# Scaling the second FFN product by ScalarE and adding it by GpSimd, in place of one VectorE instruction

## The chip, the cores and the metric

The kernel runs on one core of one Trainium2 chip. Its time is the device time of one execution in microseconds, taken as the median of several runs. Five engines work beside each other, each through its own instruction queue: TensorE (PE in the profile), VectorE (DVE), ScalarE (ACT), GpSimd (POOL) and SyncE (SP), which here only issues transfers. They wait for each other by semaphores.

## The reference

One layer on x of 4 x 2048 x 512 in float32: cross attention with 16 heads against a context of 154 rows, then a feed-forward network with quantised weights and a depthwise convolution over time. Cut to what matters:

```python
x = x + xattn(layernorm(x), ctx, ctx, Wq, bq, Wk, bk, Wv, bv, Wo, bo)
# ffn(layernorm(x)):
h = bit_linear(x_norm, w1)               # 512 -> 2048, int8 rows, ternary weights
h = silu(depthwise_conv1d(h, conv_w, conv_b))
x = x + bit_linear(h, w2)                # 2048 -> 512
```

`bit_linear` scales each row to 127 over its largest value, rounds it, and multiplies by the ternary weights; the product is scaled back by a factor per row. The last line is what the change is about: the product of `w2`, times a factor per row, added to the residual x.

## The kernel before

The 8192 rows of x are cut into 16 blocks of 512 rows (NB = 16, four to a batch), and each block into 4 tiles of 128 rows (TT = 4), so that one bank of PSUM, 128 x 512 in float32, holds a tile. The work runs in slots, s from -1 to 17. A slot works on up to four blocks at once: block s + 1 gets its first normalisation, its queries and their score maxima (`do_q`), block s its attention (`do_a`), block s - 1 the first FFN product, convolution and SiLU (`do_f`), and block s - 2 the second FFN product and the residual (`do_m`). The order of instructions on each engine is written out by hand in the function `slot` of each engine.

A slot has two halves. In the first, a loop over the 16 tiles of the hidden layer, TensorE multiplies (`mm1`), VectorE dequantises (`dequant`, L1345) and applies the middle tap (`taps`, L1420), ScalarE applies the first tap and the exponentials of the attention, and GpSimd the last tap (L571, L573). VectorE also takes the statistics of the next x there (`norm1_part`, L1318): its first waits for x to have been loaded (`x_in`), and stands between the hidden tiles 2 and 3. In the second half come the projections, the maxima of SiLU, the second normalisation, the second FFN product (`mm2`), the scaling of the hidden tiles by GpSimd (L576) and the score maxima of the next block (`maximum`, L1505).

The second product of a block fills four banks of PSUM, one for each tile of rows (`ybank`). VectorE takes each bank away with one instruction (`result`, L1552): bank times the factor `s2` per row, plus x in the ring `xr`, back into `xr`. It counts this on `out_ok`. TensorE waits on `out_ok` where it uses a bank again, and SyncE where it stores the rows (`store_rows`, L442).

`xr` is a ring of four blocks. Block s + 2 is loaded in slot s + 1 into the place from which block s - 2 was stored in slot s. So SyncE waits at the head of a slot for all stores of the slot before (`stored`, L450) and then issues the load (L454, shown at L393, where its function stands).

ScalarE writes the normalised x into the buffer `xn` in the first half of a slot (`normalise1`), TensorE turns it, and the low parts of the attention's output (`al`) use the same buffer until the output projection is done (`op_ok`). From there until the next slot's `normalise1` it is empty.

## Time and profile before

| | us |
|---|---|
| median of 3 runs | 1737.54 |
| lowest and highest run | 1737.44, 1740.79 |
| the profiled execution | 1740.04 |
| its span, first to last instruction | 1738.3 |

| engine | busy us | share of the span |
|---|---|---|
| TensorE | 1558.2 | 90% |
| VectorE | 1433.3 | 82% |
| ScalarE | 1028.6 | 59% |
| GpSimd | 937.3 | 54% |

Busy time is the time in which an engine ran an instruction. It is an average over stages: an engine that is busy for 54% of the span may still be the one that the others wait for in one stage. The chain that ended last is followed back from the last instruction to what released each step; "issue" in it is time in which the engine waited for nothing that the profile shows. The 64 instructions of L1552 take 740 ns each in the median.

### The profile page before, as it was taken

How to read it: one execution, taken by the hardware profiler on the slowest of the kernel's cores; microseconds unless marked ns; L12 is line 12 of the kernel's file. 1: busy time of each engine (PE TensorE's matmuls, PEld its weight loads, DVE VectorE, ACT ScalarE, POOL GpSimd, SP SyncE). 2: the span in 40 equal slices, each digit the busy share in tenths (PEclk: the TensorE clock that was granted, in tenths of full speed). 3: DMA queues.
4: the chain of work that ended last, by engine and by line, in shares of the span. 5: the costliest groups of instructions: out<-in, count | busy, mean ns of one | idle time of the engine just before them, and what ended most of it. 6: DMA issues, size and time to landing. Idle time of an engine off the chain costs nothing.

```text
span 1738.3 us, 24605 instructions
## 1 busy us (share of the span) xinstructions
PE 1558.2 (90%) x9198; PEld 909.3 (52%) x9198; DVE 1433.3 (82%) x2217; ACT 1028.6 (59%) x1851; POOL 937.3 (54%) x774
## 2 busy tenths in 40 slices
PE   5978789799999999999999999999999999998875
PEld 3437446364646464555546464646555554646322
DVE  4485579789797979797988989797979798997887
ACT  3203138393948576675839393857667584939362
POOL 3000017475656484766747565757476675757453
PEclk9975879799999999999999999999999999999887
DMA  5551020202121030303130201103130303020000
GB/s 151 161 141 34 0 62 1 61 1 62 33 42 60 1 86 1 86 1 90 19 86 1 61 26 35 52 5 85 19 86 1 86 1 86 1 62 1 27 20 31
DMA packets 77558, 80.99 MB, mean 47 GB/s; under 512 B 29248, under 2 KB 55104, under 8 KB 76927
## 3 DMA queue, kind: packets, MB, share of 16 engines
q1 hardware_dynamic: 77439, 79.43, 16.9%
q8 instruction: 72, 1.18, 0.3%
q14 instruction: 47, 0.39, 0.1%
HBM read 34.55 MB, written 19.42 MB: 31 GB/s over the span
## 4 chain that ended last, share of the span: by engine, by line
DVE 38%; issue 22%; PE 16%; ACT 12%; POOL 10%; DMA 1%; SPq 0%; DVEq 0%; ACTq 0%; POOLq 0%
DVE negm L1505 9%; DVE h L1420 8%; POOL h L573 5%; ACT hqb L1022 5%; DVE gall L1345 5%; ACT pexp L1064 4%; POOL gall L571 4%; PE ps L598 3%; DVE qhl L1466 2%; PE ps L742 2%; PE ps L748 2%; DVE hl L1462 2%; DVE xr L1552 1%; PE ps L918 1%; DVE nw L1304 1%
## 5 line engine op out<-in xcount | busy, mean ns | idle before, releaser
L571 POOL TENSOR_TENSOR gall<-gall,cw 128x512 f32<-128x512 f32 x235 | 251.3, 1069 | 257.8 <-DVE h L1420 257.8
L573 POOL TENSOR_TENSOR h<-h,gall 128x512 f32<-128x512 f32 x235 | 329.9, 1404 | 18.4
L576 POOL TENSOR_TENSOR h<-h,r 128x512 f32<-128x512 f32 x240 | 306.4, 1324 | 43.9 <-DVE qb L1545 28.1
L1420 DVE SCALAR_TENSOR_TENSOR h<-gall,cw,h 128x512 f32<-128x512 f32 x256 | 258.6, 1015 | 63.6 <-ACT h L1083 63.6
L742 PEld LDWEIGHTS ps<-va,pexp 128*128 128x128 f32 x2048 | 268.4, 197 | 30.0 <-issue 10.9
L748 PE MATMUL ps<-xqT,w1T 128*128 128x512 f16 x1024 | 260.7, 383 | 17.9 <-DVE gall L1345 17.2
L1345 DVE SCALAR_TENSOR_TENSOR gall<-ps,bias,srow 128x512 f32<-128x512 f32 x256 | 190.1, 743 | 103.9 <-PE ps L748 79.1
L742 PE MATMUL ps<-va,pexp 128*128 128x33 f32 x2048 | 265.6, 275 | 0.0
L918 PE MATMUL ps<-w2T,hqb 128*128 128x512 fp8e4 x960 | 242.5, 381 | 0.0
L1022 ACT ACTIVATE hqb<-h 128x512 f16<-128x512 f32 x256 | 156.0, 669 | 126.0 <-PE ps L918 120.6
L1083 ACT ACTIVATE h<-gall,cb,cw 128x512 f32<-128x512 f32 x256 | 221.7, 866 | 8.5
L1064 ACT ACTIVATE pexp<-ps 128x512 f32<-128x512 f32 x320 | 178.9, 586 | 65.5 <-PE ps L719 28.9
L1505 DVE TENSOR_REDUCE negm<-ps 128x4 f16<-128x616 f32 x256 | 188.7, 789 | 7.8 <-PE ps L856 5.3
L580 POOL TENSOR_TENSOR nw<-nw,mhalf 128x4 f32<-128x4 f32 x16 | 16.3, 1016 | 331.4 <-DVE nw L1520 331.4
L598 PE MATMUL ps<-hl,WqT 128*128 128x512 f16 x768 | 173.2, 383 | 19.9 <-DVE hl L1462 19.9
L835 PE MATMUL ps<-WoT,pexp 128*128 128x512 f16 x512 | 164.7, 383 | 5.3 <-DVE xn L1483 4.3
L1088 ACT ACTIVATE h<-h 128x512 f32<-128x512 f32 x256 | 156.5, 675 | 21.8 <-POOL h L573 21.6
L853 PE MATMUL ps<-kB,qhl 128*128 128x308 f16 x512 | 123.7, 318 | 33.8 <-DVE qhl L1466 23.3
L748 PEld LDWEIGHTS ps<-xqT,w1T 128*128 128x128 fp8e4 x1024 | 99.3, 111 | 102.5 <-DVE gall L1345 29.5
L1022 ACT ACTIVATE r<-ps 128x512 f32<-128x512 f32 x16 | 9.6, 598 | 218.7 <-PE ps L900 218.7
L918 PEld LDWEIGHTS ps<-w2T,hqb 128*128 128x128 f16 x960 | 89.3, 98 | 90.1 <-issue 15.9
L598 PEld LDWEIGHTS ps<-hl,WqT 128*128 128x128 f16 x768 | 74.7, 99 | 112.2 <-issue 28.1
(216 smaller groups left out, 2359.4 us busy)
## 6 DMA issues: line engine op xcount, KB each, us to landing
qs<-qhl SPq DMA_DIRECT2D x192, 128.0 KB, 2.6
xr<-in_x SPq DMA_DIRECT2D x16, 1024.0 KB, 5.6
out<-xr SPq DMA_DIRECT2D x64, 256.0 KB
h<-in_L_ffn_w SPq DMA_DIRECT2D x8, 1024.0 KB, 8.4
kst<-kh_scratch SPq DMA_DIRECT2D x32, 38.5 KB
h<-in_L_xattn_Wk SPq DMA_DIRECT2D x1, 1024.0 KB, 5.7
xr<-in_ctx SPq DMA_DIRECT2D x1, 1024.0 KB
h<-in_L_xattn_Wv SPq DMA_DIRECT2D x1, 1024.0 KB, 10.6
```

Of the source, the lines that this page charges most:

```text
L571: gp.tensor_tensor(right, right, cw[:, c, 2:3].to_broadcast([P, TB]), ALU.mult).then_inc(c2m_ok, 1)
L573: gp.tensor_tensor(hc(c), hc(c), right, ALU.add).then_inc(c2p_ok, 1)
L576: gp.tensor_tensor(hc(c), hc(c), r2[:], ALU.mult).then_inc(u_ok, 1)
L598: r = mm(bank, a, b_, start=i == 0, stop=i == n - 1, **kw)
L742: r = mm(o, pr[:, t * P:(t + 1) * P], rhs, start=j == 0 and t % 2 == 0, stop=j == J, skip_group_check=True)
L748: r = mm(F[(c + 1) % 2], w1T[:, k, c * P:(c + 1) * P], xqT[:, k, :], start=k == 0, stop=k == KT - 1)
L918: r = mm(bank, hq(c)[:, i * P:(i + 1) * P], w2T[:, c, :], start=False, stop=c == CT - 1)
L1022: return nc.scalar.activation(o, i, ACT.Copy, **kw)
L1064: nc.scalar.activation(pexp[:, i % 3, :], A[i % 2], ACT.Exp, scale=1.0 / QS).then_inc(e_ok, 1)
L1345: ve.scalar_tensor_tensor(out=g[:, c % 4, 1:TB + 1], in0=F[(c + 1) % 2], scalar=bias1[:, c:c + 1], in1=srow[:], op0=ALU.add, op1=ALU.mult) ...
L1420: ve.scalar_tensor_tensor(out=hc(c), in0=g[:, c % 4, 1:TB + 1], scalar=cw[:, c, 1:2], in1=hc(c), op0=ALU.mult, op1=ALU.add).then_inc(c1_ok, 1)
L1505: ve.tensor_reduce(negm[:, i, k * J:(k + 1) * J].rearrange("p (b e) -> p b e", b=2), banks, AX.X, ALU.max, negate=True).then_inc(mx_ok, 1)
```

## The change

For slots 2 to 14 (`by_adds(s)`) the single VectorE instruction is replaced by two. ScalarE copies the bank, scaled by the factor per row, into `xn` (`y_scaled`, counted on `ys_ok`); the first of the four copies stands before its copy of the row scales (`r2_copy`), the other three behind its quantisation of x. GpSimd then adds `xn` to `xr` (`add`, counted on `add_ok`). The first of its four additions stands ahead of its 16 scalings, the others behind the 5th, 9th and 13th. TensorE waits on `ys_ok` where it waited on `out_ok`. ScalarE's next `normalise1` waits until the four additions have read `xn`. SyncE stores three of the four row blocks where it stored all four, and the fourth behind the transfer of the turned maxima (`negmT`). Slots 15 to 17 keep VectorE's instruction, with new counts on `out_ok`.

```diff
+        def by_adds(s):
+            return 2 <= s < NB - 1
@@ SyncE
-                def store_rows():
-                    for i in range(TT):
-                        sp.wait_ge(out_ok, at(s, 4, i + 1 - 8))
+                def store_rows(rows=range(TT)):
+                    for i in rows:
+                        if by_adds(s):
+                            sp.wait_ge(add_ok, at(s, 4, i + 1 - 8))
+                        else:
+                            sp.wait_ge(out_ok, at(s, 4, i + 1 - 4 * (NB - 1)))
                         sp.dma_start(of[bass.ds((s - 2) * TB + i * P, P), :], xr[:, (m + 2) % 4, i, :]).then_inc(stored, 16)
...
                 if do_m and do_a:
-                    store_rows()
+                    store_rows(range(TT - 1 if by_adds(s) else TT))
                 if do_q:
                     sp.wait_ge(mtc, at(s, 1, 2))
                     sp.dma_start(qs[3 * HD:3 * HD + 1, :, :], negmT[:]).then_inc(m_in, 16)
+                if by_adds(s):
+                    store_rows((TT - 1,))
@@ GpSimd
+                def add(i):
+                    pool.wait_ge(ys_ok, at(s, 4, i + 1 - 8))
+                    gp.tensor_tensor(xr[:, (m + 2) % 4, i, :], xr[:, (m + 2) % 4, i, :], xn[:, i, :], ALU.add).then_inc(add_ok, 1)
+
+                if by_adds(s):
+                    add(0)
                 if do_f:
                     pool.wait_ge(r2c, at(s, 1, 0))
-                    scaled(SCALE.pool(s))
+                    if by_adds(s):
+                        scaled(range(0, 5))
+                        add(1)
+                        scaled(range(5, 9))
+                        add(2)
+                        scaled(range(9, 13))
+                        add(3)
+                        scaled(range(13, CT))
+                    else:
+                        scaled(SCALE.pool(s))
@@ TensorE: the same in turn_xq (4 - 8) and mm2 (2 - 8)
                         if do_m and s != NB - 1:
-                            pe.wait_ge(out_ok, at(s, 4, 3 - 8))
+                            pe.wait_ge(ys_ok, at(s, 4, 3 - 8))
@@ ScalarE
+                def y_scaled(i):
+                    if i == 0:
+                        act.wait_ge(op_ok, at(s, TT, TT))
+                    act.wait_ge(y_ok, at(s, TT, i + 1 - 2 * TT))
+                    copy(xn[:, i, :], ybank(s, i), scale=s2[:, m % 2, i:i + 1]).then_inc(ys_ok, 1)
...
+                    if first == 0 and by_adds(s - 1):
+                        act.wait_ge(add_ok, at(s, 4, -8))
...
+                if by_adds(s):
+                    y_scaled(0)
                 if do_f:
                     r2_copy()
...
+                if by_adds(s):
+                    for i in range(1, TT):
+                        y_scaled(i)
@@ VectorE: the same at result(1)
-                if do_a and do_m:
+                if do_a and do_m and not by_adds(s):
                     result(0)
...
-                    if do_a and do_m and s != NB - 1 and n in (5, 13):
-                        result(2 + n // 13)
```

The next two pairs show how the instructions stand. A row gives the line, the instruction, what it writes and reads, and the semaphores that it waits for; the lines of the changed kernel are some 10 to 40 higher. First SyncE's queue at the end of slot 6 and the head of slot 7, before:

```order
L477 DMA fx_scratch<-xr 2x512 [waits x2_ok]
L478 DMA fx_scratch<-xr 1x512
L442 DMA out<-xr 128x512 [waits out_ok] x4
L484 DMA qs<-negmT 1x16x512 [waits mtc]
L393 DMA xr<-in_x 128x4x512 [waits stored]
L473 DMA qs<-qhl 32x4x512 [waits s_ok,ql_ok,qh_ok]
L473 DMA qs<-qhl 32x4x512 x11
```

and after:

```order
L486 DMA fx_scratch<-xr 2x512 [waits x2_ok]
L487 DMA fx_scratch<-xr 1x512
L451 DMA out<-xr 128x512 [waits add_ok] x3
L493 DMA qs<-negmT 1x16x512 [waits mtc]
L451 DMA out<-xr 128x512 [waits add_ok]
L399 DMA xr<-in_x 128x4x512 [waits stored]
L482 DMA qs<-qhl 32x4x512 [waits s_ok,ql_ok,qh_ok]
L482 DMA qs<-qhl 32x4x512 x11
```

The last of four stores has moved behind the transfer of the maxima and stands just ahead of the load of the next x (`xr<-in_x`), which waits for it; the stores now wait for GpSimd's additions.

Then GpSimd's queue in the second half of such a slot, from the power for the second normalisation (`nw`) to the next slot's first tap, before:

```order
L580 TENSOR_TENSOR nw<-nw,mhalf 128x4 [waits ln2]
L576 TENSOR_TENSOR h<-h,r 128x512 [waits r2c,ln2]
L576 TENSOR_TENSOR h<-h,r 128x512 x15
L571 TENSOR_TENSOR gall<-gall,cw 128x512 [waits c1_ok]
L573 TENSOR_TENSOR h<-h,gall 128x512 [waits c2m_ok]
```

and after:

```order
L591 TENSOR_TENSOR nw<-nw,mhalf 128x4 [waits ln2]
L595 TENSOR_TENSOR xr<-xr,xn 128x512 [waits ys_ok,ln2]
L587 TENSOR_TENSOR h<-h,r 128x512 [waits r2c]
L587 TENSOR_TENSOR h<-h,r 128x512 x4
L595 TENSOR_TENSOR xr<-xr,xn 128x512 [waits ys_ok]
L587 TENSOR_TENSOR h<-h,r 128x512 x4
L595 TENSOR_TENSOR xr<-xr,xn 128x512 [waits ys_ok]
L587 TENSOR_TENSOR h<-h,r 128x512 x4
L595 TENSOR_TENSOR xr<-xr,xn 128x512 [waits ys_ok]
L587 TENSOR_TENSOR h<-h,r 128x512 x3
L582 TENSOR_TENSOR gall<-gall,cw 128x512 [waits c1_ok]
L584 TENSOR_TENSOR h<-h,gall 128x512 [waits c2m_ok]
```

Four additions (`xr<-xr,xn`) stand among the 16 scalings (`h<-h,r`), the last of them behind 13 scalings.

## Rows read from the trace of the kernel before

**Rows 1.** The page: chain that ended last, and a group of part 5.
```profile
DVE 38%; issue 22%; PE 16%; ACT 12%; POOL 10%; DMA 1%; SPq 0%; DVEq 0%; ACTq 0%; POOLq 0%
...
L573 POOL TENSOR_TENSOR h<-h,gall 128x512 f32<-128x512 f32 x235 | 329.9, 1404 | 18.4
```

**Rows 2.** Timeline of GpSimd, slots 5 to 7: start us, us, what [idle before <-releaser].
```profile
699.52 20.06 POOL L576 TENSOR_TENSOR h<-h,r 128x512 f32<-128x512 f32 x16 [1.88 <-DVE qb L1545]
...
789.98 1.02 POOL L580 TENSOR_TENSOR nw<-nw,mhalf 128x4 f32<-128x4 f32 x1 [17.94 <-DVE nw L1520]
792.88 20.06 POOL L576 TENSOR_TENSOR h<-h,r 128x512 f32<-128x512 f32 x16 [1.88 <-DVE qb L1545]
818.17 1.04 POOL L571 TENSOR_TENSOR gall<-gall,cw 128x512 f32<-128x512 f32 x1 [5.23 <-DVE h L1420]
819.29 1.30 POOL L573 TENSOR_TENSOR h<-h,gall 128x512 f32<-128x512 f32 x1
```

**Rows 3.** Timeline of VectorE, end of slot 6.
```profile
790.15 0.74 DVE L1552 SCALAR_TENSOR_TENSOR xr<-ps,s,xr 128x512 f32<-128x512 f32 x1
...
795.34 0.74 DVE L1552 SCALAR_TENSOR_TENSOR xr<-ps,s,xr 128x512 f32<-128x512 f32 x1
796.03 3.62 DVE L1505 TENSOR_REDUCE negm<-ps 128x4 f16<-128x616 f32 x5
...
800.23 5.73 DVE L1505 TENSOR_REDUCE negm<-ps 128x4 f16<-128x616 f32 x8
805.88 0.74 DVE L1552 SCALAR_TENSOR_TENSOR xr<-ps,s,xr 128x512 f32<-128x512 f32 x1
```

**Rows 4.** Timeline of VectorE, first half of slot 7.
```profile
817.34 0.75 DVE L1420 SCALAR_TENSOR_TENSOR h<-gall,cw,h 128x512 f32<-128x512 f32 x1 [1.29 <-ACT h L1083]
818.01 0.69 DVE L1318 BATCH_NORM_STATS2 st<-xr 128x6 f32<-128x512 f32 x1
...
831.37 0.74 DVE L1345 SCALAR_TENSOR_TENSOR gall<-ps,bias,srow 128x512 f32<-128x512 f32 x1
```

**Rows 5.** Waits of VectorE (total us, times, longest), 818.2 to 831.3 and 913.5 to 926.7.
```profile
DVE h L1420 <- ACT h L1083: 2.3, 3, 1.1
...
DVE h L1420 <- ACT h L1083: 2.1, 3, 0.9
```

**Rows 6.** Timeline of TensorE, end of slot 6.
```profile
795.57 0.43 PE L853 MATMUL ps<-kB,qhl 128*128 128x308 f16 x2 [0.38 <-DVE qhl L1466]
...
799.47 0.43 PE L853 MATMUL ps<-kB,qhl 128*128 128x308 f16 x2
```

**Rows 7.** Timeline of ScalarE, end of slot 6.
```profile
789.20 0.60 ACT L1022 ACTIVATE r<-ps 128x512 f32<-128x512 f32 x1 [14.14 <-PE ps L900]
...
804.81 2.37 ACT L1022 ACTIVATE hqb<-h 128x512 f16<-128x512 f32 x4 [8.59 <-PE ps L918]
807.08 2.08 ACT L1022 ACTIVATE xqT<-ps 128x512 f16<-128x512 f16 x4
809.22 0.59 ACT L1022 ACTIVATE negmT<-ps 16x512 f16<-16x512 f16 x1
```

**Rows 8.** Timeline of SyncE's queue, head of slot 7.
```profile
810.45 0.58 SPq L393 DMA_DIRECT2D xr<-in_x  x1
```

**Rows 9.** Line L393's landings, SyncE's last wait, VectorE's and SyncE's last rows.
```profile
DMA to landing us min/median/max: 5.3/5.6/6.3
...
SPq L73 <- DMA out<-xr: 1.8, 1, 1.8
...
1732.98 2.72 DVE L1552 SCALAR_TENSOR_TENSOR xr<-ps,s,xr 128x512 f32<-128x512 f32 x4 [5.10 <-PE ps L1002]
...
1733.76 2.31 SPq L501 DMA_DIRECT2D out<-xr  x4
```

**Rows 10.** Timeline of GpSimd and VectorE around a masked slot.
```profile
886.26 20.06 POOL L576 TENSOR_TENSOR h<-h,r 128x512 f32<-128x512 f32 x16 [1.88 <-DVE qb L1545]
...
913.35 0.69 DVE L1318 BATCH_NORM_STATS2 st<-xr 128x6 f32<-128x512 f32 x1
```

More of the change, by code:

```diff
@@ L322, in build @@
         out_ok = sem("out_ok")
+        ys_ok = sem("ys_ok")
+        add_ok = sem("add_ok")
         stored = sem("stored")
@@ L499, in slot @@
                     for i in range(TT):
-                        sp.wait_ge(out_ok, at(s, 4, i + 1 - 8))
+                        sp.wait_ge(out_ok, at(s, 4, i + 1 - 4 * (NB - 1)))
                         sp.dma_start(of[(s - 2) * TB + i * P:(s - 2) * TB + (i + 1) * P, :],
@@ L871, in turn_xq @@
                         if k == 2 and do_m and s != NB - 1:
-                            pe.wait_ge(out_ok, at(s, 4, 4 - 8))
+                            pe.wait_ge(ys_ok, at(s, 4, 4 - 8))
                         bank = xq_half(k)
@@ L912, in mm2 @@
                             else:
-                                pe.wait_ge(out_ok, at(s, 4, 2 - 8))
+                                pe.wait_ge(ys_ok, at(s, 4, 2 - 8))
                         elif s == NB and i >= 2:
-                            pe.wait_ge(out_ok, at(s, 4, i - 1 - 8))
+                            pe.wait_ge(out_ok, at(s, 4, i - 1 - 4 * (NB - 1)))
                         mm(bank, negh[0:1, :], csum2[:], start=True, stop=False)
@@ L995, in slot @@
                 if s == NB + 1:
-                    pe.wait_ge(out_ok, at(s, 4, 4 - 12))
+                    pe.wait_ge(out_ok, at(s, 4, 4 - 4 * NB))
                     for i in range(TT):
@@ L1626, in slot @@
                         q_low(k)
-                if do_a and do_m:
+                if do_a and do_m and not by_adds(s):
                     result(1)
```

## The prediction

> **What bounds the kernel now.** I read the page first: the chain that ended last goes through VectorE for 38% of the span, more than through any other engine [rows 1]. A share doesn't price an edit, so I then read one round in order of time, engine by engine. Thirteen rounds (slots 2 to 14) are changed. A usual one lasts 93.4 us: the scaling by GpSimd starts at 699.52 at the end of slot 5 and at 792.88 at the end of slot 6 [rows 2]. I look at the end of slot 6 and the start of slot 7, and ask at each edit which wait ends last.
>
> At the end of a slot VectorE reduces 16 score groups (L1505) at 0.706 us each (8 in 5.65 us), and of its four residual additions (L1552) two stand among them and two ahead of them [rows 3]. In the first half of the next slot VectorE waits three times for ScalarE, 2.3 us together, up to 831.37; behind that it has work until the next slot's end with one short gap, and what comes late there stays late [rows 4, 5].
>
> **Part 1: four VectorE additions go.** They look like 4 x 0.74 us x 13 = 38 us. Few of these are on the path.
> - Addition 0 runs from 790.15 to 790.89, while VectorE waits for GpSimd's power, which ends at 789.98 + 1.02 = 791.00. Worth 0 [rows 2, 3].
> - Addition 1 starts at 795.34 and VectorE goes on at 796.03; the first score product runs from 795.57 to 796.00. Worth 0.03 at most; I take 0 [rows 3, 6].
> - Addition 2 delays the reduction after it to 800.23. Without it VectorE would be ready at 799.57, but TensorE's product for it runs from 799.47 to 799.90. Worth 0.3. TensorE keeps up from there, at 0.70 us a group ((799.47 - 795.57 - 0.42 for the start of a new bank) / 5), so addition 3 is worth its whole 0.7. The reductions would end 1.06 us earlier, at 807.7 in place of 808.8.
>
> In a masked slot (the next slot begins a new batch: ends of slots 3, 7, 11) TensorE has more to do for a group and sets the pace of the first half, so only addition 3 counts, 0.7.
>
> **Part 2: four ScalarE scalings come.** The nearest rows are ScalarE's roundings and copies, 2.37 and 2.08 us for four, so 0.5 to 0.6 each [rows 7]. Scaling 0 fits into the 14 us in which ScalarE idles ahead of its copy of the row scales; 1 and 2 fit into the 8.59 us in which it waits for the last product. Scaling 3 can't: it needs the end of that product, and four roundings, four copies and the turned maxima stand behind it. Before, ScalarE took 804.81 to 809.16 for roundings and copies and sent the maxima at 809.22. Now, with the product done some 0.3 us earlier (addition 2 no longer holds up TensorE), it is 804.5 + 0.57 + 4.35 = 809.4. So the maxima leave about 0.15 us later than before, although VectorE is ready 1.06 us earlier: the gain of part 1 is gone. Where TensorE isn't sped up (masked slots) I take 0.4. Bounds of this term: -1.06 (if ScalarE didn't count) and +0.57 (the whole scaling).
>
> **Part 3: four GpSimd additions come, and the last store waits for them.** Before, GpSimd scaled 16 tiles in 20.06 us (1.254 each) from 792.88, and idled 5.23 us before 818.17. The new additions have the form of L573, 1.30 us on its own; I take 1.28 in a row. GpSimd ends at 792.88 + 20.06 + 4 x 1.28 = 818.1, just in time for 818.17: this alone costs 0. The roundings find their tiles ready, five of them by 792.88 + 1.28 + 5 x 1.254 = 800.4 [rows 2].
>
> What isn't free is the order. The last row block is complete after 13 scalings and 4 additions: 792.88 + 13 x 1.254 + 4 x 1.28 = 814.3, in place of 805.88 + 0.74 = 806.6. SyncE stores it behind the maxima, then waits until the store has landed, and only then issues the load of the next x (L393), as that goes into the buffer just stored. Before, the load went out at 810.45 [rows 8], four us after addition 3. The store's landing: at the kernel's end the last VectorE addition ends at 1732.98 + 2.72 = 1735.70, and SyncE's wait for the store at 1733.76 + 2.31 + 1.8 = 1737.87, so 2.17. The load takes 5.3 to 6.3, median 5.6 [rows 9]. So x is there at 814.3 + 2.15 + 5.6 = 822.05.
>
> VectorE wants x for its statistics (L1318) at 818.01, between dequantisation 2 and 3 of this slot [rows 4]. It will wait 4.05 us. Queued behind the wait are dequantisation 3 and the taps, and TensorE's sixth FFN product waits for the former; TensorE and ScalarE are some microseconds behind VectorE there and have about 1 us in hand. VectorE makes up the 2.3 us in which it waited for ScalarE, since ScalarE's taps are then ready [rows 5]. 1.75 us stay, and nothing behind gives them back.
>
> After a masked slot GpSimd starts at 886.26 and VectorE wants x only at 913.35, 27.1 us later, not 25.1 [rows 10]. x would be there at 907.7 + 7.75 = 915.4, 2.05 late, and VectorE has 2.1 us of idle behind [rows 5]: 0 by this way, and the 0.4 of part 2 stays.
>
> A store of slot s delays the load in slot s + 1, and loads are issued up to slot 14. So 12 loads are delayed: 9 usual ones and 3 behind masked slots. Slot 15 loads nothing; it gets part 2's 0.15, and GpSimd working until VectorE's first tap, 0.3 together.
>
> The page "DMA: Bandwidth & Descriptors" of the Trainium skill (Anatomy of one DMA) gives a transfer a fixed 2.0 us and 436 GB/s on top, measured for transfers issued by GpSimd; as an estimate that is 2.6 us for the store and 4.4 for the load, 7.0 together, and the result would be near 1748 us. The rows have 7.75 for the two, on SyncE's queue, and I go by these.
>
> **The sum.** 9 x 1.75 = 15.8, 3 x 0.4 = 1.2, slot 15 0.3: 17.3 us. The profiled execution took 1740.04 us with a span of 1738.3; the median of the runs is 1737.54, 2.5 below it. The change is added to the median: **1755 us**, 1.0% slower. Bounds of the delay chain: additions at 1.04 (L571, which reads one tile), a store at 1.8 (SyncE's wait alone) and a load of 5.3 leave 0.1 us a slot, near 1740; additions at 1.40 (the mean of L573 [rows 1]) and a load of 6.3 make it 2.9, with 1.2 behind masked slots, near 1768. I take 1.28, as VectorE stands still for two of the four additions.
>
> **Rivals.**
> - *The delay is longer* (0.17): the taps, run without pause after the wait, meet GpSimd's work more than before, or the transfers of the maxima and of the third block come in the way. For: GpSimd's L573 takes 1.30 us alone and 1.40 on average, so the two engines do hinder each other. Against: VectorE and GpSimd met there before, too. With 1.2 us more in each of 12 slots: 14 more, 1769.
> - The page "SBUF — State Buffer" of the Trainium skill (the single rule) lets a VectorE instruction with two SBUF inputs and a GpSimd instruction that reads SBUF exclude each other whole. By that the tap at 817.34, the only such one in GpSimd's added 5.2 us, waits up to 0.75 us, which the wait for x covers except in slot 15.
> - *The load is hidden: not slower* (0.13). Place: VectorE's wait at 818.01. It decides at 820.3: x before that is absorbed by the 2.3 us of idle, so it needs 1.75 us less than my chain. Then part 2's cost stays: 13 x 0.2 = 2.6, 1740; or, if ScalarE's end doesn't bind either, VectorE's gain comes through: 10 x 1.06 + 3 x 0.7 = 12.7 us less, 1725. For: the bounds just reach it. Against: each link would have to be at its shortest.
> - *Half the delay* (0.08): x lands near 821, 0.8 us a slot, 1746.
>
> **Chances.** Forecast (1748 to 1763) 0.62, longer 0.17, half 0.08, hidden 0.13 (0.05 faster by the freed VectorE, 0.08 no change). About 0.2%, 3.5 us, is what can be told from no change here. Faster 0.05, same 0.08, slower 0.87. The range of 1743 to 1770 leaves out most of the hidden case and the far end of the longer one.
>
> **What would show it.** L1318 gets an idle time before it, ended by the load: near 4 us in nine slots and 2 in three. The load goes out some 6 us later than before within the slot. The reductions end 1 us earlier, but the next slot's first exponential doesn't come earlier. GpSimd's idle of 5.2 us is gone. I am wrong if L1318 has no wait, if it has one and the slot is still 93.4 us long, or if ScalarE's first exponential comes over 0.6 us later.

## The result, and the profile after

| | before | after |
|---|---|---|
| median of 4 runs, us | 1739.16 | 1761.94 |
| lowest and highest run | 1737.44, 1743.97 | 1758.11, 1777.02 |
| the profiled execution; its span | 1740.04; 1738.3 | 1758.11; 1756.3 |
| VectorE, ScalarE, GpSimd busy, us | 1433, 1029, 937 | 1400, 1058, 1009 |

The ratio is 1.0143 with an interval of 1.0079 to 1.0206: slower. Between the medians lie 22.8 us, where 17.3 were forecast; 1755 us was 0.4% low, and the sign was right. But the sum behind it was not: the wait that it priced is there and costs about half of what it said, and as much again comes from something that it doesn't name, TensorE's clock. The profiled execution of one experiment, "before with a still later load", was a slow one, 1.0% above the median of its runs, so only its rounds are read and not its time. Every count of rounds below comes from one profiled execution of each kernel.

The page of after: the chain that ended last, and the groups that answer to L573 [rows 1], to VectorE's additions and to GpSimd's scalings (busy, mean ns | idle before, releaser).

```profile
DVE 26%; POOL 24%; issue 20%; PE 19%; ACT 5%; DMA 5%; SPq 0%; DVEq 0%; POOLq 0%; ACTq 0%
...
L584 POOL TENSOR_TENSOR h<-h,gall 128x512 f32<-128x512 f32 x235 | 339.5, 1445 | 18.4
...
L587 POOL TENSOR_TENSOR h<-h,r 128x512 f32<-128x512 f32 x240 | 308.0, 1316 | 19.5 <-ACT r L1048 15.7 <-DVE qb L1585 3.8
```

VectorE's share of the chain fell from 38% to 26%, and yet the kernel is slower; a transfer now has 5% of it. The waits of VectorE in after (total us, times, longest) name that transfer, and the view of its line gives its landing:

```profile
DVE st L1358 <- DMA xr<-in_x: 33.4, 12, 4.1
...
DMA to landing us min/median/max: 5.1/5.4/6.0
```

Now the place that the prediction worked out, end of slot 6 and head of slot 7, engine by engine. GpSimd's power starts at 792.70 in after and at 789.98 in before [rows 2], so 2.72 is taken off to compare. GpSimd in after:

```profile
792.70 1.02 POOL L591 TENSOR_TENSOR nw<-nw,mhalf 128x4 f32<-128x4 f32 x1 [17.94 <-DVE nw L1560]
795.60 1.27 POOL L595 TENSOR_TENSOR xr<-xr,xn 128x512 f32<-128x512 f32 x1 [1.88 <-DVE qb L1585]
796.82 6.29 POOL L587 TENSOR_TENSOR h<-h,r 128x512 f32<-128x512 f32 x5
...
815.52 1.28 POOL L595 TENSOR_TENSOR xr<-xr,xn 128x512 f32<-128x512 f32 x1
816.75 3.82 POOL L587 TENSOR_TENSOR h<-h,r 128x512 f32<-128x512 f32 x3
821.20 1.04 POOL L582 TENSOR_TENSOR gall<-gall,cw 128x512 f32<-128x512 f32 x1 [0.63 <-DVE h L1460]
```

The last addition ends at 816.80, which is 814.1 on before's scale. The idle of 5.23 us [rows 2] is down to 0.63. SyncE's queue in after, the store of the last row block and the load behind it:

```profile
816.83 0.33 SPq L451 DMA_DIRECT2D out<-xr  x1
818.86 0.39 SPq L399 DMA_DIRECT2D xr<-in_x  x1
```

ScalarE in after; its last scaling stands at 807.25, ahead of the four roundings (compare [rows 7]):

```profile
807.25 0.69 ACT L1048 ACTIVATE xn<-ps,s 128x512 f32<-128x512 f32 x1 [5.30 <-PE ps L944]
807.84 2.35 ACT L1048 ACTIVATE hqb<-h 128x512 f16<-128x512 f32 x4
...
811.99 0.57 ACT L1048 ACTIVATE negmT<-ps 16x512 f16<-16x512 f16 x1
```

VectorE in after; the first row of the fence is of the round before, 698.70 to 792.70 (compare [rows 3, 4]). Its additions are gone from the reductions, and the tap at 820.14, which I call tap 0, takes 0.98 us where it took 0.75:

```profile
730.09 0.69 DVE L1358 BATCH_NORM_STATS2 st<-xr 128x6 f32<-128x512 f32 x1 [2.98 <-DMA xr<-in_x]
...
802.65 7.86 DVE L1545 TENSOR_REDUCE negm<-ps 128x4 f16<-128x616 f32 x11 [0.28 <-PE ps L879]
...
820.14 0.98 DVE L1460 SCALAR_TENSOR_TENSOR h<-gall,cw,h 128x512 f32<-128x512 f32 x1 [1.33 <-ACT h L1109]
824.85 0.69 DVE L1358 BATCH_NORM_STATS2 st<-xr 128x6 f32<-128x512 f32 x1 [3.73 <-DMA xr<-in_x]
...
826.11 0.74 DVE L1460 SCALAR_TENSOR_TENSOR h<-gall,cw,h 128x512 f32<-128x512 f32 x1
```

So far it goes as forecast: a late addition, a late store, a late load, a wait of VectorE. What the forecast doesn't have is seen when the time is cut into rounds, from one power of GpSimd to the next. Round 7, say, is the 792.70 to 887.5 that holds slot 7 (the expectations below call it slot 7). Lengths in us, with the mean granted clock of TensorE where it isn't 1.00:

| round | 3 | 4 masked | 5 | 6 | 7 | 8 masked | 9 | 10 | 11 | 12 masked | 13 | 14 |
|---|---|---|---|---|---|---|---|---|---|---|---|---|
| after | 94.35 | 102.35 (.93) | 94.16 | 94.00 | 94.77 | 95.74 | 95.05 | 99.24 (.93) | 94.00 | 95.64 | 98.98 (.95) | 93.95 |

In before a usual round is 93.4 and a masked one 95.3. The windows of after show round 10, round 11, and the fall of the clock inside round 10 (window, length, busy us of PE, PEld, DVE, ACT, POOL, granted clock, DMA share, GB/s):

```profile
1078.30:1177.50 99.20, 93.74 (x530) 55.99 (x528) 79.58 (x127) 65.31 (x117) 64.09 (x52) 0.93 0.14 38
1177.50:1271.50 94.00, 87.77 (x530) 51.96 (x529) 78.67 (x127) 64.77 (x117) 65.19 (x52) 1.00 0.21 50
1098.00:1102.00 4.00, 2.78 (x15) 1.08 (x13) 1.50 (x2) 3.03 (x6) 4.00 (x4) 1.00 0.03 8
...
1106.00:1110.00 4.00, 4.00 (x18) 2.66 (x19) 0.84 (x2) 2.75 (x6) 2.44 (x3) 0.50 0.69 249
1110.00:1114.00 4.00, 4.00 (x16) 2.51 (x15) 2.53 (x4) 2.66 (x5) 1.87 (x2) 0.50 0.00 0
...
1118.00:1122.00 4.00, 4.00 (x33) 3.12 (x31) 2.52 (x4) 3.93 (x9) 1.97 (x3) 1.00 0.02 4
```

Both rounds have the same 530 matmuls; in round 10 they take 6 us more, as TensorE runs from about 1102.5 to 1116 at half of the granted clock, 1.2 GHz in place of 2.4. Ahead of that stands a stretch in which TensorE was busy for 2.78 of 4 us. The clock falls so in rounds 4, 10 and 13, for 13.7, 13.7 and 10.2 us. The Trainium skill, page "TensorE: Matmul & The Clock Gate", Part 1, has the same two levels in its table, 1.2 and 2.4 GHz; the trace agrees, with 0.50 and 1.00.

The budget of the spans, 1756.3 - 1738.3 = 18.0 us:
- usual rounds, those with a fall taken at 94.0: 8.0; masked rounds, against 95.34 in before, 0.40, 0.40 and 0.33, together 1.1; the last changed round, 15: 0.4. Together 9.5, the steady loss.
- three falls: 102.35 - 95.74 = 6.6, 99.24 - 94.0 = 5.2, 98.98 - 94.0 = 5.0: 16.8.
- the other way: round 0, whose code is unchanged, 5.5 shorter in after (its mean clock 0.85 against 0.75), a short fall in round 3 of before 1.4, the end of the program 1.5: 8.4.

That makes 17.9. The parts of a round with a fall are an estimate: in round 13 x came later than in round 6, so of its 5.0 some 1.2 belong to the wait.

TensorE's rows at the head of slot 7 show what differs ahead of a fall: the end of its first FFN product that is done ahead, then the first attention score. In after, with the start of the next projection (856.90) as the last row:

```profile
810.57 0.39 PE L889 MATMUL ps<-identh,negm 128*16 128x128 f16 x4 [0.75 <-DVE negm L1545]
...
812.18 1.95 PE L774 MATMUL ps<-xqT,w1T 128*128 128x512 f16 x8
814.89 0.59 PE L743 MATMUL ps<-qs,kst 97*128 97x512 f16 x2 [0.76 <-DMA qs<-negmT]
815.96 0.39 PE L743 MATMUL ps<-qs,kst 97*128 97x512 f16 x1 [0.47 <-ACT pexp L1090]
...
856.90 3.40 PE L624 MATMUL ps<-hl,WqT 128*128 128x512 f16 x15 [1.88 <-DVE hl L1502]
```

In before:

```profile
806.68 0.40 PE L875 MATMUL ps<-identh,osb 128*128 128x128 f16 x4 [0.22 <-DVE xr L1552]
807.38 0.44 PE L853 MATMUL ps<-kB,qhl 128*128 128x308 f16 x2 [0.31 <-DVE negm L1505]
...
808.79 0.39 PE L863 MATMUL ps<-identh,negm 128*16 128x128 f16 x4 [0.75 <-DVE negm L1505]
...
810.11 1.89 PE L748 MATMUL ps<-xqT,w1T 128*128 128x512 f16 x8
812.12 0.59 PE L717 MATMUL ps<-qs,kst 97*128 97x512 f16 x2
813.19 0.39 PE L717 MATMUL ps<-qs,kst 97*128 97x512 f16 x1 [0.47 <-ACT pexp L1064]
```

The score starts at the same point (814.89 - 2.72 = 812.17 against 812.12). But TensorE gets there earlier, as VectorE's additions no longer hold up its turns and score maps (0.22 and 0.31 us of idle in the first two rows of before), and stands for 0.76 us until the turned maxima have landed. Before, there was no pause at that place; both have the next one, 0.47 for the exponential. Both also have a pause of 0.75 us some 4 us ahead of the score, for VectorE's last reduction, and one of 1.3 us (before) or up to 1.9 (after) some 63 us into the round. No fall followed the latter in any trace; behind the former stands the short one in round 3 of before. So length alone doesn't make a fall; what after has more of is a second pause of 0.75 us close behind the first. The first theory for the falls, argued from this, is that they follow pauses of TensorE that are longer than before: the one ahead of the first score, and the one that VectorE's wait for x causes some 32 us into the round. The rival is that they come from elsewhere: from GpSimd's additions, or from the wait for x alone.

### The profile page after: what moved, and what is told of

It is laid out like the page before. It is cut to its first block, busy times and chain, and to the rows that moved or that the text cites. A ratio compares the mean times of both kernels' runs of the same rounds, so it can differ in the third digit from the quotient of the medians.

```text
span 1756.3 us, 24682 instructions
## 1 busy us (share of the span) xinstructions
PE 1562.1 (89%) x9198; PEld 917.6 (52%) x9198; DVE 1400.1 (80%) x2165; ACT 1058.3 (60%) x1903; POOL 1009.3 (57%) x826
## 4 chain that ended last, share of the span: by engine, by line
DVE 26%; POOL 24%; issue 20%; PE 19%; ACT 5%; DMA 5%; SPq 0%; DVEq 0%; POOLq 0%; ACTq 0%
POOL h L584 8%; POOL h L587 7%; DVE h L1460 7%; POOL gall L582 6%; DVE gall L1385 5%; PE ps L768 4%; PE ps L624 3%; DMA xr<-in_x 2%; PE ps L944 2%; POOL xr L595 2%; PE ps L774 2%; ACT hqb L1048 2%; DVE hl L1502 2%; DVE negm L1545 2%; PE ps L879 1%
## 5 line engine op out<-in xcount | busy, mean ns | idle before, releaser
L584 POOL TENSOR_TENSOR h<-h,gall 128x512 f32<-128x512 f32 x235 | 339.5, 1445 | 18.4
L774 PE MATMUL ps<-xqT,w1T 128*128 128x512 f16 x1024 | 267.2, 390 | 26.6 <-DVE gall L1385 24.5
L1048 ACT ACTIVATE xn<-ps,s 128x512 f32<-128x512 f32 x52 | 35.3, 679 | 276.0 <-PE ps L944 276.0
```

The lines of the kernel that those rows point to most:

```text
L584: gp.tensor_tensor(hc(c), hc(c), right, ALU.add).then_inc(c2p_ok, 1)
L774: r = mm(F[(c + 1) % 2], w1T[:, k, c * P:(c + 1) * P], xqT[:, k, :], start=k == 0, stop=k == KT - 1)
L1048: return nc.scalar.activation(o, i, ACT.Copy, **kw)
```

## The experiments

Each is timed beside the kernel before on the same chip, and ratios are to that. "Pause" without more is TensorE's ahead of its first attention score; it comes some 21 us into a usual round, the middle one some 49 us into it. In the expectations of the first four runs theory A is the late load and B the added work of GpSimd and ScalarE; in the later ones C is falls of the clock behind TensorE's pauses, and D is that the added work brings the clock down.

**The fourth addition directly behind the third.** It is the kernel after with the last row block complete four scalings earlier.

```diff
@@ GpSimd
                         add(2)
-                        scaled(range(9, 13))
                         add(3)
-                        scaled(range(13, CT))
+                        scaled(range(9, CT))
```

> The changed kernel with one edit: GpSimd's fourth addition stands directly behind the third (after 9 scalings) and not behind 4 more; the work is the same. Theory A (late load): the last row block is complete 5.0 us earlier, 809.1 where it was 814.1 by the clock of slot 6 before, its store goes out right behind the maxima, near 810.4, and x lands near 817.9, when VectorE wants it. L1358's wait (33.4 us over 12 slots) falls under 3 us, a usual slot is back at 93.4 us, and the clock doesn't fall in steady slots: 1737 to 1742 us. Theory B (it is GpSimd's and ScalarE's added work, or their meeting VectorE in SBUF, that costs): GpSimd's sum of work is unchanged, so 1755 us and more stay, and falls of the clock come as before.

Measured: 1764.24 us, 1.0142 (1.0121 to 1.0164). The wait for x and the first score of round 10:

```profile
DVE st L1357 <- DMA xr<-in_x: 4.1, 5, 1.3
...
1103.55 0.59 PE L742 MATMUL ps<-qs,kst 97*128 97x512 f16 x2 [0.76 <-DMA qs<-negmT]
```

The wait went from 33.4 us to 4.1, and usual rounds without a fall from 94.0 to 93.68; the kernel is no faster. Four rounds have a fall now, and round 15 one too. The pause of 0.76 is still there, and the middle pause grew from 0.94 to between 1.15 and 1.46. So the wait for x isn't what makes the kernel slow: taking it away is worth 0.32 us a round, and the expectation, which let it be the whole, missed. The 0.32 us that a round is still longer than before are then those of ScalarE's tail and of tap 0 (0.08 and 0.24, by the kernel without additions below).

**Before with a late load.** VectorE's additions stay; the last store goes behind the turned maxima and GpSimd's 16th scaling.

```diff
+                late = 2 <= s < NB - 1
-                    store_rows()
+                    store_rows(range(TT - 1 if late else TT))
...
+                if late:
+                    sp.wait_ge(u_ok, SCALE.done(s, CT - 1))
+                    store_rows((TT - 1,))
```

> The kernel before with one edit: in slots 2 to 14 SyncE sends the last row block behind the maxima and waits for GpSimd's 16th scaling first, so that only the load of x is late. No addition, no scaling by ScalarE. x lands at 812.9 + 2.05 + 5.3 = 820.3 by the clock of slot 6, 2.3 us after VectorE wants it. Theory A: VectorE waits 2.3 us in nine slots and about 0.3 in three, and the idle behind takes it up: a usual slot stays 93.4 to 93.5 us; if the pause alone makes the clock fall, single slots have stretches at half clock and are 5 to 7 us longer, so 1738 to 1755 us. Theory B: nothing but the transfers has changed, 1737 to 1741 us and no fall of the clock.

Measured: 1740.80 us, 1.0014 (0.9998 to 1.0030). Waits of VectorE:

```profile
DVE st L1322 <- DMA xr<-in_x: 25.3, 10, 3.2
```

Usual rounds without a fall are 93.1 to 93.9, 93.5 on average, with waits of 2.4 to 3.2 us: they cost under 0.2 us a round, as VectorE absorbs nearly all of them. Two rounds of 96.57 us have a fall: round 10, behind a middle pause of 1.64 us, and masked round 4, a short one.

**Before with a still later load.** As the last, with a second store of the same rows and a wait for it ahead of the load.

```diff
+                    sp.wait_ge(stored, 64 * (s - 1))
+                    sp.dma_start(again_d[:, :], xr[:, (m + 2) % 4, TT - 1, :]).then_inc(again, 16)
+                    sp.wait_ge(again, 16 * (s - 1))
```

> As the last one, and SyncE besides waits for the store, writes the same row block once more to a scratch tensor, and waits for that before it issues the load: x lands 2.05 us later still, at 822.35, 4.3 us after VectorE wants it in nine slots and 2.3 us in three. Theory A: of 4.3 us some 2.7 are taken up (the wait of 3.36 us in the changed kernel left 0.65), so 1.6 us in each of nine slots and 0 to 0.3 in three, 15 us: 1753 us without a fall of the clock, and up to 1770 with three or four falls of 5 us. Theory B: 1737 to 1741 us, the same as before.

Measured: 1786.52 us, 1.0245 (1.0209 to 1.0281), above the 1770 that was expected at most. Waits of VectorE, and TensorE's pause in round 11:

```profile
DVE st L1328 <- DMA xr<-in_x: 50.0, 12, 5.2
...
1238.23 1.04 PE L758 MATMUL ps<-xqT,w1T 128*128 128x512 f16 x4 [1.46 <-DVE gall L1355]
```

In round 10, which has no fall, the wait is 3.9 us and the round 94.72, 1.36 us longer than before: VectorE absorbs 2.5 of it. So the prediction's way of pricing a wait (its length less what VectorE makes up) holds where the wait is as long as it thought. In seven usual rounds the wait makes TensorE pause for 1.46 to 2.13 us, and in all seven the clock falls right behind it; in the two with pauses of 0.82 and 0.88 it doesn't fall there. So a late x can take the clock away too (the kernel's other three runs have mean clocks of 0.927 to 0.944, against 0.948 to 0.958 before), and in after it did so once: in round 13 TensorE paused 1.35 us for it, the longest of its kind there (the next, 1.24 in round 9, had no fall).

**The statistics two tiles later** in after, so that x may be late. The edit acts in every slot, and GpSimd's power and the end of the statistics move back by one tile.

```diff
-                    if do_q and 2 <= c < 2 + TT:
-                        norm1_part(c - 2)
+                    if do_q and 4 <= c < 4 + TT:
+                        norm1_part(c - 4)
```

> The changed kernel with one edit: VectorE takes the four statistics of x at the hidden tiles 4 to 7 and not 2 to 5 (the power on GpSimd one tile later). The load is as late as in the changed kernel, only nobody waits for it. Theory A: L1358's wait is gone, a usual slot is 93.3 to 93.6 us, TensorE doesn't pause there and the clock stays up: 1737 to 1743 us. Theory B: 1755 us and more, as in the changed kernel.

Measured: 1789.44 us, 1.0288 (1.0270 to 1.0306), 27 us slower than after. The wait for x is gone. TensorE in round 10:

```profile
1123.27 0.59 PE L743 MATMUL ps<-qs,kst 97*128 97x512 f16 x2 [1.15 <-DMA qs<-negmT]
```

The pause is 1.08 to 1.28 in three rounds, the middle one 1.60 to 1.63, and nine of twelve rounds have a fall. This missed by nearly 50 us, in the wrong direction, and is the second kernel without the wait for x and with the loss. Some of that loss is the edit's own: round 2, which has no additions yet, already has a middle pause of 1.41 us with a fall behind it, where after has 0.95 and none.

**No additions on GpSimd.** The output lacks the second FFN product; the stores wait for ScalarE's scalings, and ScalarE no longer waits for the additions.

```diff
-                    pool.wait_ge(ys_ok, at(s, 4, i + 1 - 8))
-                    gp.tensor_tensor(xr[...], xr[...], xn[:, i, :], ALU.add).then_inc(add_ok, 1)
+                    pass
```

> The changed kernel without GpSimd's additions (the second FFN product isn't added to the output); the stores wait for ScalarE's scalings, so the load goes out early. Theory C: ScalarE's tail and VectorE's freed place are the same as in the changed kernel, so TensorE has its pause of 0.75 us ahead of the first score and the clock falls in some slots: usual slots without a fall 93.4 to 93.7 us, 1752 to 1766 us. Theory D, if it is GpSimd's work: 1737 to 1742 us without falls.

Measured: 1764.97 us, 1.0147 (1.0117 to 1.0178): the whole loss without the additions. VectorE's tap 0 in round 6 and TensorE's first score in round 10:

```profile
721.72 0.75 DVE L1457 SCALAR_TENSOR_TENSOR h<-gall,cw,h 128x512 f32<-128x512 f32 x1 [1.28 <-ACT h L1108]
...
1098.71 0.59 PE L742 MATMUL ps<-qs,kst 97*128 97x512 f16 x2 [0.76 <-DMA qs<-negmT]
```

The pause is there, with falls right behind it in three usual rounds. A usual round without a fall is 93.44, so GpSimd's additions cost 0.24 us a round in the first experiment's kernel (93.68): with them, tap 0 runs beside a scaling of GpSimd and takes 0.98 us (VectorE's fence above), without them 0.75.

**More work for VectorE.** The first experiment's kernel with two maxima that nobody reads (0.68 us each) among the reductions, where the additions stood.

```diff
+                    if by_adds(s) and n in (5, 13):
+                        k = 2 * s + n // 13
+                        ve.tensor_reduce(fill[:, k:k + 1], xr[:, m, 0, :], AX.X, ALU.max)
```

> The run before with the fourth addition early, and one edit: VectorE gets two instructions with no use (a maximum over 128x512 in SBUF, 0.6 us each) among the score reductions, where two of its additions stood. Theory C (falls of the clock): with its additions gone VectorE lets TensorE through the reductions 1 us earlier, TensorE then stands still 0.75 us ahead of the first attention score, which waits for the maxima's transfer (0 to 0.13 us before), and after this longer pause the clock falls to half in some slots. The fillers bring TensorE's pauses of 0.22 and 0.31 us back and take most of the pause of 0.75 us away: no fall near 24 us behind GpSimd's power, usual slots 93.6 to 94.1 us, 1741 to 1748 us although VectorE does more. Theory D (GpSimd and ScalarE do more, and this brings the clock down): falls as before, and the time stays at 1760 to 1768 us.

Measured: 1747.88 us, 1.0059 (1.0033 to 1.0084), 16 us faster than the same kernel without the useless work. TensorE in round 10:

```profile
1094.27 0.59 PE L743 MATMUL ps<-qs,kst 97*128 97x512 f16 x2 [0.48 <-DMA qs<-negmT]
```

The pause is 0.28 shorter, a usual round without a fall is as long as before (93.70 against 93.68), and of the four falls in rounds 3 to 14, two behind this pause and two behind the middle one, none is left; a masked round has one now. The steady work grew and the rounds kept their length, so the gain is the falls. It isn't a test of one pause alone, though: the middle pause is back from 1.15 to 1.46 to 1.02 as well, and the useless work makes a new pause of 0.64 us ahead of the reductions.

**The last bank by VectorE.** ScalarE and GpSimd take banks 0 to 2; VectorE's `result(3)` stands where it stood, and all stores go ahead of the maxima.

```diff
@@ VectorE
+                    if by_adds(s) and n == 13:
+                        result(3)
@@ SyncE
-                    store_rows(range(TT - 1 if by_adds(s) else TT))
+                    store_rows((0, 1, 3, 2) if by_adds(s) else range(TT))
```

> The changed kernel, but the fourth bank is taken by VectorE as before, and ScalarE and GpSimd do only the first three; the stores go out in the order 0, 1, 3, 2, all ahead of the maxima. ScalarE has nothing added behind the last product, the load of x is on time, and the reductions end about 0.35 us earlier. Theory C: the maxima leave 0.3 to 0.4 us earlier, TensorE's pause ahead of the first score stays near 0.1 to 0.3 us, and the clock keeps up: usual slots 93.0 to 93.2 us, 1732 to 1738 us. Theory D: three quarters of the added work are there, so falls of the clock come, 1750 us or more.

Measured: 1737.37 us, 0.9988 (0.9969 to 1.0007): 25 us faster than after, not to be told from before. TensorE in round 10:

```profile
1086.20 0.59 PE L741 MATMUL ps<-qs,kst 97*128 97x512 f16 x2
1087.26 0.39 PE L741 MATMUL ps<-qs,kst 97*128 97x512 f16 x1 [0.47 <-ACT pexp L1088]
```

No pause ahead of the first score, no fall, and a usual round of 93.12, which is 0.24 less than before: three additions off VectorE are worth that much, when nothing is put on ScalarE's tail.

**One scaling alone.** Before, with one ScalarE copy that nobody reads (0.63 us) ahead of the roundings.

```diff
+                if 2 <= s < NB - 1:
+                    act.wait_ge(y_ok, at(s, TT, -TT))
+                    copy(xn[:, 3, :], xr[:, m, 3, :])
```

> The kernel before with one ScalarE copy of 128x512 (0.6 us, its result isn't used) put behind the last product of the second FFN matmul and ahead of the four roundings, in slots 2 to 14; VectorE, GpSimd and the transfers stay. It has the place of scaling 3 of the changed kernel. Theory C: the maxima and the first score come 0.5 to 0.6 us later, TensorE's work ahead of them comes 0 to 0.4 later, so its pause ahead of the score is 0.3 to 0.7 us; a usual slot is 93.8 to 94.0 us, and falls of the clock come in few slots: 1744 to 1760 us. If the falls need VectorE's freed place (part 1) and not ScalarE's tail: no falls, 1744 to 1747 us.

Measured: 1742.62 us, 1.0041 (1.0026 to 1.0056), a little under both ranges that were expected. TensorE in round 10:

```profile
1093.79 0.59 PE L717 MATMUL ps<-qs,kst 97*128 97x512 f16 x2 [0.37 <-DMA qs<-negmT]
```

**VectorE's relief alone.** Before without additions 2 and 3 of VectorE (those rows lack the product).

```diff
-                        result(2 + n // 13)
+                        dve.wait_ge(y_ok, at(s, TT, (2 + n // 13) + 1 - 2 * TT))
+                        ve.memset(tick2[...], 0.0).then_inc(out_ok, 1)
```

> The kernel before without VectorE's additions 2 and 3 in slots 2 to 14 (their rows lack the second FFN product; a memset of 128x1 gives the signal), nothing in their place. It is part 1 alone, which I priced as a gain of 1.06 us a slot at most. Theory C: the reductions end 1 us earlier, the first score only 0.3 us, since ScalarE's tail and the maxima's transfer set it; TensorE's pause ahead of it grows to 0.6 to 0.8 us. A usual slot without a fall is 93.0 to 93.2 us, but the clock falls in some slots, so 1740 to 1760 us: less work and not faster. If the pause doesn't matter: 1733 to 1736 us.

Measured: 1734.27 us, 0.9985 (0.9967 to 1.0003). The 1740 to 1760 of theory C missed, and the time is the one given for "the pause doesn't matter"; the pause stayed shorter than the 0.6 to 0.8 us that the theory worked with. TensorE in round 10:

```profile
1087.18 0.59 PE L718 MATMUL ps<-qs,kst 97*128 97x512 f16 x2 [0.50 <-DMA qs<-negmT]
```

The two halves of the pause: ScalarE's scaling makes the maxima late, 0.37 (up to 0.41; usual rounds 93.63, no fall); VectorE's relief makes TensorE early, 0.50 (usual rounds 92.78, one fall, in a masked round of 101.72). In the usual rounds each alone is harmless; together they make about 0.75.

**Roundings behind the maxima.** The first experiment's kernel with two of ScalarE's four early roundings moved behind its copy of the row scales, so that the maxima leave early again; then with one of them.

```diff
-                    for c in range(EARLY if do_a else CT):
+                    for c in range((2 if by_adds(s) else EARLY) if do_a else CT):
...
+                if by_adds(s):
+                    for c in range(2, EARLY):
+                        rounded(c)
```

> The kernel with the fourth addition early, and two of the four roundings of ScalarE moved from ahead of the turned maxima to behind the copy of the row factors (srow). The maxima leave about 1 us earlier, when VectorE is ready. Theory C: TensorE's pause ahead of the first score goes from 0.75 us to nearly nothing, the clock doesn't fall there, and a usual slot is 93.0 to 93.5 us, limited by ScalarE's work up to the first exponential: 1732 to 1745 us. Theory D: falls as before, 1755 us or more.

Measured: 1795.38 us, 1.0316 (1.0285 to 1.0346). TensorE in round 10:

```profile
1119.55 0.59 PE L742 MATMUL ps<-qs,kst 97*128 97x512 f16 x2
1121.43 0.39 PE L742 MATMUL ps<-qs,kst 97*128 97x512 f16 x1 [1.28 <-ACT pexp L1089]
```

The first pause is gone and the second, for the exponential, is 1.28: ScalarE now does the two roundings ahead of it. Seven of nine usual rounds fall right there. With one rounding moved (3 for 2 in the diff):

> The changed kernel with the fourth addition early, and one of ScalarE's four roundings (not two, as in the run that came out at 1795 us) moved behind the copy of the row factors. All the added work of the change is there. Theory C: the maxima leave 0.4 to 0.5 us earlier, so TensorE's pause ahead of the first score goes from 0.75 to 0.3 to 0.5 us, and the one behind it, for the first exponential, stays near 0.5 to 0.7 us, since ScalarE is just ready. In 54 usual slots with a first pause of 0.5 us or less no fall was seen there, so none here or one in a masked slot: usual slots 93.1 to 93.4 us, 1731 to 1742 us. If the second pause grows past 0.75 us, falls come again: 1745 us and more. Theory D (added work brings the clock down): 1758 us or more.

Measured: 1767.11 us, 1.0177 (1.0151 to 1.0204). TensorE in rounds 6 and 9:

```profile
721.04 0.59 PE L742 MATMUL ps<-qs,kst 97*128 97x512 f16 x2 [1.45 <-DMA qs<-negmT]
...
1012.51 0.59 PE L742 MATMUL ps<-qs,kst 97*128 97x512 f16 x2 [0.56 <-DMA qs<-negmT]
```

The usual pause is down to 0.56, and two usual rounds fell behind it (one of them round 6, with 1.45). But the middle pause is 1.59 to 1.66 here, and four rounds fell behind that. Both forecasts missed, as they looked at one pause and not at those that the move makes elsewhere.

**All together**, usual rounds, the clock right behind the longest pause at the first score or first exponential:

| pause, us | kernels | rounds | with a fall there |
|---|---|---|---|
| up to 0.51 | before, late load, filler, last bank, one scaling, relief alone | 54 | 0 |
| 0.54 to 0.58 | one rounding moved | 8 | 1 |
| 0.74 to 0.78 | after, early addition, later statistics, no additions | 33 | 10 |
| 1.08 to 1.45 | later statistics, roundings moved | 13 | 11 |

Masked rounds don't follow this order: 1 fall in 12 behind pauses of 0.85 to 0.90, 2 in 9 behind 0.62 to 0.72, and none in the 3 with 1.03. For the middle pause it is none behind pauses of up to 1.03, some behind 1.15 to 1.46, and most behind 1.59 to 1.66. That the pauses at these two places bring the falls in usual rounds is what the filler, the last bank and the moved roundings show, where pauses were shortened or lengthened and the falls went with them; that GpSimd's additions or the wait for x bring them is refuted by the kernels without. The pauses of 0.75 and 1.3 to 1.9 us that nearly every round has elsewhere show that a pause's length is not the whole condition, and not every equal pause at one place is followed by a fall; what decides stays open. Open too is why the middle pause is longer in the first experiment's kernel (1.15 to 1.46) than without the additions (mostly 0.95 to 1.01), and longer still with one rounding moved.

## Why the prediction was right in its time, and where its steps were wrong

**Part 1, the freed VectorE: right where it looked.** The reductions end at 810.51 - 2.72 = 807.8; 807.7 was said. To the whole round it is worth less than the 1.06 us, even with nothing put on ScalarE: 93.36 - 92.78 = 0.58. Left out was what the same 1 us does for TensorE. The rows that show it were there (its product at 799.47 beside addition 2 [rows 3, 6]), and were read only for VectorE.

**Part 2, ScalarE's tail: right in kind, too large.** The maxima leave at 811.99 - 2.72 = 809.3, 0.05 later than before, where 0.15 was taken; per usual round it is 0.08 (93.44 without the additions against 93.36). The masked rounds' 0.4 was measured as 0.33 to 0.40.

**Part 3, the late load: the chain is right link by link, the price is not.** Last row block complete 814.1 (said 814.3); from store to load 2.03 (2.15); x there 824.85 - 2.72 = 822.1 (822.05); VectorE waits 3.73 (4.05). In this round 1.4 us stay (94.77 - 93.4), not far from 1.75. The step that failed is "9 x 1.75": slot 7 isn't a usual slot. There four more transfers are issued right behind the load, which lands in 5.99 us; in the usual round 6 it goes out at 724.83 and is there at 730.09, in 5.26, and the wait is 2.98. The median landing of 5.6 [rows 9] was 0.3 too long for a usual round, and each tenth counts once the slack is used up.

How much VectorE makes up was sized too small as well. Count x's lateness from the power: before, the first statistic stands 818.01 - 789.98 = 28.03 us behind it [rows 2, 4]. The usual rounds of after without a fall:

| round | 3 | 5 | 6 | 7 | 9 | 11 | 14 |
|---|---|---|---|---|---|---|---|
| x later than that by, us | 3.71 | 3.51 | 3.36 | 4.12 | 4.41 | 3.37 | 3.30 |
| round longer than 93.36 by, us | 0.99 | 0.80 | 0.64 | 1.41 | 1.69 | 0.64 | 0.59 |

The difference is 2.71 to 2.73 in every column, and so it is in the eight such rounds of "before with a late load" and in the one of "still later load" (where it is under 2.72 the round is even shorter than 93.36, which stays open). So 2.72 us are made up where 2.3 was said: a round costs 3.36 - 2.72 = 0.64 in place of 4.05 - 2.3 = 1.75. Where this term has 15.8 us the usual rounds lost 8.0 in all. In masked rounds VectorE waits 0.9 to 1.1 us (said 2.05), and this costs nothing, as was said: without the wait they are as long (95.7 in the first experiment).

**Tap 0 beside GpSimd: covered, as the prediction had it.** It is 0.98 long in place of 0.75 [rows 4], and where x isn't late that costs 0.24 a round. In after VectorE stands still for 3 to 4 us behind it until x lands, and the table leaves nothing for tap 0 or for ScalarE's tail. The page "SBUF — State Buffer" of the Trainium skill (the single rule) has the two instructions exclude each other; the trace agrees. GpSimd's scaling beside tap 0 ends at 816.75 + 3.82 = 820.57 and tap 0 at 821.12, 0.55 later. So it is wherever in after a tap of VectorE starts while a GpSimd instruction on a 128x512 tile still has 0.2 us or more to go: 167 times, and each time the tap ends 0.54 to 0.57 us behind the other. The longest such, GpSimd's row first:

```profile
253.33 1.29 POOL L584 TENSOR_TENSOR h<-h,gall 128x512 f32<-128x512 f32 x1
...
253.35 1.82 DVE L1460 SCALAR_TENSOR_TENSOR h<-gall,cw,h 128x512 f32<-128x512 f32 x1
```

It ends at 255.17, behind 254.62, and is 1.07 us longer than its usual 0.75. Tap 0 loses only 0.23, as it starts near that scaling's end; the prediction's "up to 0.75" is not the bound, since such a tap can lose more.

**The two prices from a page.** As to the page "DMA: Bandwidth & Descriptors" of the Trainium skill (Anatomy of one DMA), the estimate from its figures of 7.0 us for both transfers is nearer than the 7.75 of the rows: the usual round has 2.03 + 5.26 = 7.3. The 2.6 for the store is too high, the 4.4 for the load too low.

**The sum.** The steady terms are 9.5 us where 17.3 was said. That 1755 came near the 1758 of the profiled run is luck: it rests on two misses of about the same size, 7.8 us too much for the wait, and nothing for TensorE's clock, which took 16.8, with 8.4 of chance and unchanged code the other way. None of the sentences under "I am wrong if" would have caught this, as none asked for TensorE's clock. "The delay is longer" (1769) is refuted too, though runs reached 1777: its mechanism, a longer delay of x, isn't what they show; the runs differ by their mean clock (0.949 at 1758.11, 0.934 at 1777.02).

## What to carry to other kernels

Work taken off one engine lets another arrive early at a wait whose end doesn't move; if that one is TensorE, a longer pause can cost far more than its own length, so list its pauses before and after and look at the granted clock round by round, not at its mean. Price a wait in a typical round, and in a second one, before multiplying by nine. If a bank must move to ScalarE and GpSimd, leave the last one, behind which the store, the maxima and the next load queue, where it ends earliest: that version took the whole loss away, though it doesn't measurably beat the kernel before.

## What the hardware showed that I had not expected

- TensorE's granted clock fell to half for 10 to 14 us after pauses of 0.75 us at one place, in a stream that keeps it busy for 93% of a round (87.77 of 94.00 us), while pauses of 1.3 to 1.9 us at another place had no fall behind them. A fall cost 5.0 to 6.6 us, behind a pause of 0.75 us 5.2, seven times as much.
- Useless work of 1.35 us a round on VectorE made a kernel 16 us faster, with TensorE's pause ahead of the first score shorter by 0.28 us and the middle one by 0.13 or more.
- Waits of 2.4 to 3.2 us on the engine with most of the chain cost under 0.2 us a round, one of 3.9 us cost 1.36, and waits of 3.9 to 5.2 us in the usual rounds, with the falls that they brought on, 48 us over the run.
- A VectorE tap that starts while GpSimd is still at work on a 128x512 tile in SBUF ends 0.55 us behind GpSimd's instruction, 167 times out of 167: it takes up to 1.82 us in place of 0.75.
